# Attention denominators from pairwise sums, paired gathers and two-group router logits in a fused attention and mixture-of-experts layer

### What is the reference?

```python
# attention, per batch entry: n = 1024 tokens, 2 heads of 64
sim = jnp.einsum('bhid,bhjd->bhij', q, k)          # q, k are RMS-normed
attn = jax.nn.softmax(sim, axis=-1)
out = jnp.einsum('bhij,bhjd->bhid', attn, v)
...
# mixture of experts: 64 experts, top 2; up (32x32 -> 64x64), gelu, down (64x64 -> 32x32)
logits = x_flat @ W_router.T                       # x_flat: 128 x 1024 (up), 128 x 4096 (down) per core
vals, idx = jax.lax.top_k(logits, top_k)
probs = jax.nn.softmax(vals, axis=-1)
Ag = A[idx]
Bg = B[idx]
Y = jnp.einsum('nkoi,nij,nkpj->nkop', Ag, xs, Bg)
out = jnp.einsum('nkop,nk->nop', Y, probs)
```

### What was edited?

Five things change. (1) VectorE adds the probabilities of key tiles 2i and 2i+1 (`dsum`, 8 additions of 128x1024 fp32), and a slot of `pT` is freed by that addition and by `values`. (2) `den` has two steps per half in place of eight; each does two sums and two heads in four groups of 32 output partitions, and `den_pick` adds the two groups of a head. (3) Two gathers, from rows 0 to 63 and 64 to 127, are issued next to each other once two banks are free. (4) The router's logits add even and odd terms in two halves of the output partitions, and VectorE adds the halves. (5) `PROGRAM` is ordered anew; the fillers `keep` (matmuls on blank data) stand elsewhere.

```diff
@@ PROGRAM (parts)
-norm1.0.0 norm1.0.1 xnT.0.0 keep.0.2 norm1.1.0 qkv.0.0 setup.0.0 norm1.1.1 ...
+norm1.0.0 norm1.0.1 norm1.1.0 xnT.0.0 keep.0.2 setup.0.0 qkv.0.0 norm1.1.1 ...
...
+... values.0.6 tables.0.3 den.0.0 den.0.1 dcopy.0.0 scores.1.0 tables.0.4 scores.1.1 tables.0.5 sel.0.0
+values.0.7 tables.0.6 ocopy.0.0 back.0.0 scores.1.2 oT.0.0 dsum.1.0 wo.0.0 scores.1.3 norm_y.0.0 values.1.0 scores.1.4 norm_y.0.1 dsum.1.1 values.1.1
+scores.1.5 norm_y.0.2 values.1.2 den.1.0 values.1.3 scores.1.6 norm_y.0.3 norm2.0.0 norm2.0.1 scores.1.7 norm2.0.2 norm2.0.3 xt.0.0 values.1.4
+dsum.1.2 logits.0.0 dsum.1.3 den.1.1 top2.0.0 prob.0.0 dcopy.1.0 values.1.5 values.1.6 x_bd.0.0 route.0.0 values.1.7 ...
+... turn_a.0.2 turn_a.0.3 norm2.1.0 keep.1.7 stage1.0.3 ...
+end.1.2 keep.1.1 end.1.3 end.1.4
@@ banks: both of a pair of gathers are taken where the even one stands
+    if _step in ("gather_b", "gather_a"):
+        _fills = [] if _i % 2 else [(_step, _r, _i), (_step, _r, _i + 1)]
@@ ScalarE, scores and dcopy
-                        act.wait_ge(S["den_filled"], NTH["den", before[0], before[1]])
+                        act.wait_ge(S["pairs_summed"], NTH["dsum", before[0], before[1] // 2])
-                    act.wait_ge(S["den_filled"], T * (r + 1))
+                    act.wait_ge(S["den_filled"], 2 * (r + 1))
@@ VectorE
+                setup(V.tensor_tensor(den_pick[:, :], ident[:, 0:DH:D1], ident[:, DH:P:D1], ALU.add))
-                emptied(V.tensor_copy(lg[:, :], filled(stage_name, r, 0)[0:HT, 0:E]))
+                bank = filled(stage_name, r, 0)
+                chain.then(V.tensor_copy(lg_odd[:, :], bank[half(1), 0:E]))
+                emptied(V.tensor_tensor(lg[:, :], bank[half(0), 0:E], lg_odd[:, :], ALU.add))
+                elif step == "dsum":
+                    n = T * r + 2 * i
+                    dve.wait_ge(S["probs_ready"], n + 2)
+                    if r == 1:
+                        dve.wait_ge(S["den_filled"], 1 + i // 2)
+                    V.tensor_tensor(psums[:, i, :, :], pT[:, n % SLOTS, :, :], pT[:, (n + 1) % SLOTS, :, :], ALU.add).then_inc(S["pairs_summed"], 1)
@@ TensorE
-                        last = M(bank[half(h), :], vv[:, i, DH * h:DH * h + DH] if step == "values" else ones[:, :], pT[:, n % SLOTS, h, :],
-                                 start=first, stop=final)
+                elif step == "den":
...
+                    pe.wait_ge(S["pairs_summed"], TH * r + 2 * i + 2)
+                    for odd in range(2):
+                        for h in range(HEADS):
+                            to = D1 * (HEADS * odd + h)
+                            last = M(bank_at(DEN_BANK)[to:to + D1, :], ones[:, :], psums[:, 2 * (i % 2) + odd, h, :], start=i == 0, stop=i == 1)
+                    last.then_inc(S["den_filled"], 1)
-                        last = M(bank[0:HT, 0:E], xt[:, t4, HT * t2h:HT * t2h + HT], wup[:, t, :], start=(t == 0), stop=(t == T - 1))
+                        last = M(bank[half(t % 2), 0:E], xt[:, t4, HT * t2h:HT * t2h + HT], wup[:, t, :], start=(t < 2), stop=(t >= T - 2))
+                    free(step, r, i)
+                    for up in range(2):
+                        close(M(ring_bank(step, r, i + up), hot_up[r][half(up), :, :, :].rearrange("e s k g -> e (s k g)"), up_tab[table][half(up), at:at + BANK],
+                                start=True, stop=True))
-                        last = M(bank[0:HT, 0:E], h_cols[r][:, o, :], wdn[:, o, :], start=(o == 0), stop=(o == D1 - 1))
+                        last = M(bank[half(o % 2), 0:E], h_cols[r][:, o, :], wdn[:, o, :], start=(o < 2), stop=(o >= D1 - 2))
```

More of the change, by code:

```diff
@@ L72 @@
 for _word in """
[L73 to L88, removed]
@@ L89 @@
-dgather_a.1.3 end.0.1 dstage1.1.1 end.0.2 dstage1.1.2 dstage2.1.0 end.0.3 dstage2.1.1 dstage1.1.3 dstage2.1.2 dstage2.1.3 end.0.4 end.1.0 end.1.1
-end.1.2 end.1.3 end.1.4
+norm1.0.0 norm1.0.1 norm1.1.0 xnT.0.0 keep.0.2 setup.0.0 qkv.0.0 norm1.1.1 qkv.0.1 squares.0.0 qkv.0.2 qkv.0.3 squares.0.1 rms.0.0 xnT.0.1 qkv.0.4
+qkv.0.5 parts.0.0 squares.0.2 kT.0.0 qT.0.0 qkv.0.6 tables.0.0 qkv.0.7 squares.0.3 rms.0.1 scores.0.0 scores.0.1 scores.0.2 values.0.0 parts.0.1
+scores.0.3 values.0.1 tables.0.1 kT.0.1 dsum.0.0 tables.0.2 values.0.2 dsum.0.1 qT.0.1 values.0.3 scores.0.4 scores.0.5 scores.0.6 values.0.4
@@ new lines @@
+center.0.0 scores.0.7 dsum.0.2 values.0.5 dsum.0.3 values.0.6 tables.0.3 den.0.0 den.0.1 dcopy.0.0 scores.1.0 tables.0.4 scores.1.1 tables.0.5 sel.0.0
+values.0.7 tables.0.6 ocopy.0.0 back.0.0 scores.1.2 oT.0.0 dsum.1.0 wo.0.0 scores.1.3 norm_y.0.0 values.1.0 scores.1.4 norm_y.0.1 dsum.1.1 values.1.1
+scores.1.5 norm_y.0.2 values.1.2 den.1.0 values.1.3 scores.1.6 norm_y.0.3 norm2.0.0 norm2.0.1 scores.1.7 norm2.0.2 norm2.0.3 xt.0.0 values.1.4
+dsum.1.2 logits.0.0 dsum.1.3 den.1.1 top2.0.0 prob.0.0 dcopy.1.0 values.1.5 values.1.6 x_bd.0.0 route.0.0 values.1.7 x_bd.0.1 slotp.0.0 gather_b.0.0
@@ new lines @@
+ocopy.1.0 sel.1.0 gather_b.0.1 gather_b.0.2 back.1.0 oT.1.0 gather_b.0.3 wo.1.0 norm_y.1.0 gather_a.0.0 gather_a.0.1 stage1.0.0 norm_y.1.1 stage1.0.1
+norm_y.1.2 norm_y.1.3 turn_a.0.0 stage1.0.2 gather_a.0.2 turn_a.0.1 gather_a.0.3 turn_a.0.2 turn_a.0.3 norm2.1.0 keep.1.7 stage1.0.3 stage2.0.0
+gelu.0.0 stage2.0.1 norm2.1.1 norm2.1.2 stage2.0.2 cols.0.0 gelu.0.1 norm2.1.3 gelu.0.2 xt.1.0 logits.1.0 cols.0.1 cols.0.2 stage2.0.3 top2.1.0
+prob.1.0 route.1.0 x_bd.1.0 gelu.0.3 slotp.1.0 gather_b.1.0 gather_a.1.0 gather_a.1.1 gather_b.1.1 cols.0.3 gather_b.1.2 dlogits.0.0 dlogits.0.1
@@ new lines @@
+x_bd.1.1 dlogits.0.2 dlogits.0.3 gather_b.1.3 top2.0.1 stage1.1.0 stage1.1.1 turn_a.1.0 stage1.1.2 route.0.1 gather_a.1.2 gather_a.1.3 turn_a.1.1
+turn_a.1.2 turn_a.1.3 prob.0.1 dgather_b.0.0 dgather_b.0.1 dgather_b.0.2 dgather_b.0.3 stage2.1.0 spread.0.0 gelu.1.0 stage2.1.1 dstage1.0.0
+dstage1.0.1 cols.1.0 stage1.1.3 stage2.1.2 dstage1.0.2 gelu.1.1 cols.1.1 dstage1.0.3 gelu.1.2 cols.1.2 stage2.1.3 gelu.1.3 cols.1.3 dgather_a.0.0
+dgather_a.0.1 dgather_a.0.2 dgather_a.0.3 dlogits.1.0 dlogits.1.1 dlogits.1.2 dlogits.1.3 dstage2.0.0 top2.1.1 dstage2.0.1 prob.1.1 dstage2.0.2
@@ L91 @@
+route.1.1 dstage2.0.3 end.0.0 end.0.1 spread.1.0 dgather_a.1.0 dgather_a.1.1 dgather_b.1.0 dgather_a.1.2 dgather_b.1.1 dgather_b.1.2 dgather_b.1.3
+dgather_a.1.3 dstage1.1.0 end.0.2 dstage1.1.1 dstage1.1.2 dstage1.1.3 dstage2.1.0 dstage2.1.1 dstage2.1.2 end.0.3 end.0.4 dstage2.1.3 end.1.0 end.1.1
+end.1.2 keep.1.1 end.1.3 end.1.4
 """.split():
@@ L129 @@
     _seen[_step] = NTH[_step, _r, _i] = _seen.get(_step, 0) + 1
[L130 to L147, removed]
+    _fills = [(_step, _r, _i)]
+    if _step in ("gather_b", "gather_a"):
+        _fills = [] if _i % 2 else [(_step, _r, _i), (_step, _r, _i + 1)]
+    _taken = []
+    for _key in _fills:
+        _banks = []
+        if _step == "scores":
+            _banks = [[0, 1], [2, 3]][_i % 2]
+        elif _step == "dstage2":
+            _banks = [] if _i else min([[0, 1], [2, 3], [4, 5]], key=lambda pair: max(_released[b] for b in pair))
+        elif emptiers(*_key):
+            if _step != "dlogits" or _i == 0:
+                _free = [4, 5] if _first < _at < _last else [0, 1, 2, 3, 4, 5]
+                if _at > PROGRAM.index(("dcopy", 1, 0)):
+                    _free.append(DEN_BANK)
+                _banks = [min([b for b in _free if b not in _taken], key=lambda b: _released[b])]
+            if _step != "dlogits" or _i == DLOGITS - 1:
+                CLOSED[_step, _r, 0 if _step == "dlogits" else _key[2]] = len(CLOSED) + 1
+        if _banks:
+            BANKS[_key] = _banks
+            BEFORE.setdefault((_step, _r, _i), []).extend(_user[b] for b in _banks if b in _user)
+            for _b in _banks:
+                _user[_b], _released[_b] = _key, max(_at, _place[EMPTIED_AT.get(_step, lambda r, i: (_step, r, i))(_r, _key[2])])
+            _taken += _banks
@@ L148 @@
+    if (_step, _r, _i) in BEFORE:
+        BEFORE[_step, _r, _i] = list(dict.fromkeys(BEFORE[_step, _r, _i]))
     _fill = fill_emptied_by(_step, _r, _i)
@@ L167, in build_program @@
         gqk, gcol = sb("gqk", [P, C]), sb("gcol", [P, 1])
-        ones = sb("ones", [P, DH])
+        ones, den_pick = sb("ones", [P, D1]), sb("den_pick", [P, HEADS])
         wup = sb("wup", [P, T, E])
@@ L202, in build_program @@
         den = sb("den", [P, BANK])
+        psums = sb("psums", [P, 4, HEADS, BANK])
         rden = sb("rden", [P, TH, HEADS])
@@ L221, in build_program @@
         gamma_rows = ydn[1][:, 0:2, :]
-        lg = sb("lg", [HT, E])
+        lg, lg_odd = [sb(name, [HT, E]) for name in ("lg", "lg_odd")]
         m8, i8, idx = sb("m8", [HT, 8]), sb("i8", [HT, 8], U32), sb("idx", [HT, 2])
@@ L258, in build_program @@
                  "norm1_ready", "norm1_by_A", "norm1_by_D", "squares_ready", "squares_summed", "scaled_ready", "hi_ready",
```

(33 more changed lines are left out.)

### Where does the old version spend its time?

The page is one execution under the profiler, slowest core; times in us unless marked ns, Lnnn a source line. Parts: engine busy times, 40 slices in busy tenths (PEclk is TensorE's granted clock), DMA queues, the critical chain, the costliest instruction groups (busy, mean ns, idle before and its releaser), DMA issues.

```text
span 164.8 us, 4894 instructions; the slowest of 8 cores (162.8 to 164.8 us)
## 1 busy us (share of the span) xinstructions
PE 135.1 (82%) x2108; PEld 80.1 (49%) x2108; DVE 103.7 (63%) x332; ACT 82.0 (50%) x128; POOL 9.8 (6%) x13
## 2 busy tenths in 40 slices
PE   0049678999999999969999989899799999689600
PEld 0025332332245223532565666456777999678600
DVE  0487679899216890565686757998816725156481
ACT  3043686762524455992135469986738801452110
POOL 4000000019500000000000000000000000000300
PEclk9999999999999999995999999999999999999985
DMA  5899994000000000000000000000000000000202
GB/s 95 202 276 213 220 230 203 4 0 0 0 0 4 0 0 2 0 0 4 2 0 4 0 4 0 0 4 0 4 4 4 6 0 8 4 4 4 51 16 66
DMA packets 2853, 6.75 MB, mean 41 GB/s; under 512 B 784, under 2 KB 1424, under 8 KB 2448
## 3 DMA queue, kind: packets, MB, share of 16 engines
q1 hardware_dynamic: 2256, 6.05, 15.1%
q10 hardware_dynamic: 576, 0.40, 1.4%
HBM read 5.92 MB, written 0.52 MB: 39 GB/s over the span
## 4 chain that ended last, share of the span: by engine, by line
PE 72%; DVE 9%; ACT 8%; issue 4%; DMA 3%; SPq 0%; DVEq 0%; ACTq 0%
PE psum L847 17%; PE psum L909 7%; PE psum L834 7%; PE psum L992 5%; PE psum L942 5%; PE psum L976 5%; PE psum L933 5%; PE psum L921 4%; DMA xin<-in_x 3%; PE psum L815 3%; PE psum L956 2%; PE psum L966 1%; ACT x_bd L362 1%; PE psum L854 1%; PE psum L925 1%
## 5 line engine op out<-in xcount | busy, mean ns | idle before, releaser
L404 ACT ACTIVATE pT<-psum,shift,exp_scale 128x1024 f32<-128x1024 f32 x16 | 19.2, 1205 | 20.4 <-PE psum L834 20.4
L847 PE MATMUL psum<-pT,early 128*64 128x512 f32 x64 | 17.7, 653 | 0.0
L847 PE MATMUL psum<-pT,ones 128*64 128x512 f32 x64 | 16.8, 610 | 0.7 <-ACT pT L404 0.7
L909 PE MATMUL psum<-up_tab,hot_up 64*128 64x512 f32 x32 | 14.5, 642 | 0.0
L992 PE MATMUL psum<-late 64*32 64x32 f32 x512 | 9.2, 193 | 1.6 <-issue 1.6
L362 ACT ACTIVATE x_bd<-xt 32x256 f32<-32x256 f32 x16 | 10.3, 642 | 0.2
L699 DVE STREAM_TRANSPOSE early<-psum 128x512 f32<-128x512 f32 x8 | 8.2, 1054 | 3.4 <-PE psum L909 3.3
L808 PE MATMUL psum<-cst,xn 128*128 128x128 f32 x8 | 1.7, 350 | 10.4 <-ACT xn L376 10.4
L992 PEld LDWEIGHTS psum<-late 64*32 64x32 f32 x512 | 8.7, 110 | 2.7 <-issue 2.5
L454 ACT ACTIVATE rows_a<-psum,slot_prob 128x512 f32<-128x512 f32 x8 | 5.5, 688 | 8.3 <-PE psum L909 7.4
L921 PEld LDWEIGHTS psum<-early,x_bd 64*64 64x64 f32 x256 | 8.0, 135 | 3.2 <-issue 2.3
(11 more groups left out here) (153 smaller groups left out, 235.1 us busy)
## 6 DMA issues: line engine op xcount, KB each, us to landing
late<-in_a_down SPq DMA_DIRECT2D x2, 512.0 KB, 11.8
late<-in_b_down SPq DMA_DIRECT2D x2, 512.0 KB, 15.5
wdn<-in_w_down SPq DMA_DIRECT2D x1, 1024.0 KB, 18.0
xin<-in_x SPq DMA_DIRECT2D x4, 128.0 KB, 5.1
up_tab<-in_a_up SPq DMA_DIRECT2D x1, 512.0 KB, 6.4
up_tab<-in_b_up SPq DMA_DIRECT2D x1, 512.0 KB, 9.4
out<-ydn SPq DMA_DIRECT2D x4, 128.0 KB, 2.4
cst<-in_shape_consts SPq DMA_DIRECT2D x1, 272.0 KB, 16.0
```

The source lines that it names most:

```text
L404: A.activation(pT[:, n % SLOTS, :, :].rearrange("p h q -> p (h q)"), bank_pair(step, r, i), ACT.Exp, bias=shift[:, 0:1], scale=exp_scale[: ...
L847: last = M(bank[half(h), :], vv[:, i, DH * h:DH * h + DH] if step == "values" else ones[:, :], pT[:, n % SLOTS, h, :], start=first, stop=f ...
L909: close(M(begin(step, r, i), hot_up[r][rows, :, :, :].rearrange("e s k g -> e (s k g)"), up_tab[table][rows, at:at + BANK], start=True, st ...
```

### How fast was the old version?

| What | Before |
|---|---|
| Time, median of 3 runs | 167.25 us |
| The profiled execution's own time / its span on the slowest core | 166.56 / 164.8 us |
| Busy over the span: TensorE matmul, VectorE, ScalarE | 135.1, 103.7, 82.0 us |
| Busy from 30 to 70 us: TensorE, VectorE | 40.0, 24.1 us |
| Busy from 70 to 102 us: TensorE, VectorE | 29.5, 22.4 us |
| Chain that ended last: TensorE, VectorE, ScalarE | 72%, 9%, 8% |
| Mean granted TensorE clock of that core | 0.974 |

### What was expected?

The prediction took TensorE to bound the kernel where the change acts. Gains of 4 us from attention, 4 from 70 to 102 us, 2 around the first and 2 from the last router sum, about 12, gave 155 us, range 149.5 to 160.5.

### Did it help?

Faster: a run takes 5.6% less time than it did.

| | Before | After |
|---|---|---|
| Time, median | 167.23 us (4 runs) | 157.74 us (156.98 to 159.28, 4 runs) |
| Ratio to before, 95% interval | | 0.944, 0.937 to 0.952 |
| Span of the slowest core in the profiled execution | 164.8 us | 155.9 us |
| Busy: TensorE matmul, VectorE, ScalarE | 135.1, 103.7, 82.0 us | 117.0, 113.1, 80.9 us |
| Chain that ended last: TensorE, VectorE, ScalarE | 72%, 9%, 8% | 46%, 26%, 12% |

TensorE lost 18.1 us of busy time and 9.5 us of it reached the end. First the groups of the kernel after: TensorE's by shape, with busy us and mean ns of one, then idle before.

The account below looks back on a forecast made before the run.

Parts of the forecast that it names:

- The TensorE terms: Matmul time TensorE loses: denominators about 10 us, gathers 5.5, router sums 4; about 19 us in all, less some 2 of fillers.
- Whether four groups of 32 columns overlap: Denominators' four steps of four matmuls: 4 us if the column groups overlap as the halves do, 7 to 8 if only two do.
- The additions: Eight additions on VectorE of about 1.3 us each, 10.3 us on top of 24.1 busy from 30 to 70 us.
- the router's two added copies: Cost of the split router logits: two copies added to each router, 0.25 us each.
- 4 us from attention: Attention, 30 to 70 us: shrinks by about 4 us, not 10, because VectorE's own work becomes the floor.
- The floor that the forecast itself gave: Stretch from 30 to 70 us: VectorE's own 34.4 us of work, additions included, limit how far it can shrink.
- 4 us from 70 to 102 us, by the gathers and for want of a stretch at the lower clock: Stage from 70 to 102 us: 4 us gained from paired gathers and no stretch at the lower clock.
- 2 us around the first router sum: Around the first router sum: 2 us of the total gain.
- 2 us from the last router sum: Last router sum falls from 3.88 us to about 2; its route to the down tables follows it, so 2 us gained.
- The way to the other side: Attention: exponentials wait for VectorE's additions, scores and values stall TensorE, its clock falls; 169 us, slower given chance 0.04.

### Why was the prediction right on the time, and where its sum was off?

The forecast was 155 us, 149.5 to 160.5, from a gain of about 12 us; measured were 157.74 us and a gain of 9.5. The main cause is TensorE time taken out where TensorE set the pace: its busy time fell from 135.1 to 117.0 us. Two parts show it when they alone are undone: with the denominators back on TensorE the kernel took 164.3 us (the first gather came 3.7 us later), and with the router's logits in one group 160.2 us. With each gather issued by itself it took 162.1 us, but that shows less: the gathers' busy time rose only from 9.3 to 10.8 us, against 14.5 before, since in the new order gathers stand next to each other and overlap all the same, and 1.5 us of the loss are one later product at a lower clock. The new order without these parts took 169.7 to 172.0 us, so it didn't bring the gain by itself; the new parts in the old order were not run.

- The TensorE terms held in sum. About 19 us of matmuls were to go, less some 2 of fillers; 18.1 us of busy time went. The denominators were put at 10 us, from pairs of 0.9 us, and gave 12.2. Whether four groups of 32 columns overlap was left open; they do: one step's four matmuls took 1.06 us, and the denominators fell from 16.8 to 4.6 us.
- The additions held: 1.3 us each were forecast, 1.255 measured. Of the router's two added copies of 0.25 us each one was wrong: a copy (0.23 us) and an addition (0.22) took the place of one copy (0.22).
- "4 us from attention": 3.4 us to the first gather, but the closeness is luck. The new order puts two value products ahead of that gather and one short step behind it; with the same work in both, the attention gained about 6 us, an estimate. The floor that the forecast itself gave, 34.4 us of VectorE's work in a stretch of 40, left 5.6 and not 4. The reason given, that VectorE's own work becomes the floor, is right for a part of the stretch. With the additions cut to an eighth the kernel gained 2.8 us, but up to 39.5 us nothing moved: there TensorE's matmuls and the exponentials set the pace. Of what VectorE lost behind that, 1.4 us reached the first gather.
- "4 us from 70 to 102 us, by the gathers and for want of a stretch at the lower clock": the size was right (4.2 us), by luck, and the reason wrong. Issuing the gathers singly cost 0.7 us of that stage, not 4. The stretch at the lower clock did not go away: before, the clock was 0.55 of full speed, near the 1.2 GHz level, from 74.7 to 78.2 us, behind a TensorE that had waited 1.4 us for ScalarE; after, it was 0.75 from 63.3 to 70 us, behind 2.03 us without work that end 0.1 us after ScalarE's copy of the transposed tokens. It cost the slowest core about 1.6 us both times: one core of eight kept the full clock in either kernel, and took 1.94 us in place of 3.50 for the same two products before, and 5.0 in place of 6.65 from the first router sum to the first gather after. That core after had the same 2.04 us without work, so the wait alone does not decide it. What left this stage are the last two value products, 3.43 us long before, which the new order puts ahead of the first gather.
- "2 us around the first router sum" is a term that was mis-sized: the stage got 1.3 us shorter. Putting the long sum back moved it by 0.3 us alone. TensorE was busy 8.8 of the 13 us from 90 to 103 us after the change, VectorE 11.5 and ScalarE 11.2: what TensorE saves there is waited away. Gathers issued singly cost 2.5 us in this stage, 1.5 of them by the clock.
- "2 us from the last router sum": 1.8 us by the two traces, 1.85 with that sum put back. Hardly anything runs beside it, and VectorE waits 1.4 us for its result, so all of it shows.
- Missing from the sum was the end: from the last router sum on the kernel takes 1.8 us more than before (29.0 to 30.8). TensorE's unexplained gaps grew there from 2.1 to 3.0 us, and a wait of 1.5 us for ScalarE's copies of the second half's tables is new. That such gaps turn on the number of instructions ahead is shown: 36 matmuls of eight columns, put at the start where TensorE is idle, left the stages between the first gather and the last router sum as they were, moved the first gap by 36 records, and raised all gaps of this last stage from a median of 2.95 to 3.8 us over the cores, and the stage itself, with the router sum, from 32.9 to 34.3.
- The way to the other side that the forecast named, exponentials that wait for VectorE's additions until TensorE's clock falls, showed in two of its steps and did not weigh: one exponential waited 1.15 us for an addition, but with the additions cut to an eighth it started no earlier, and the clock did fall, but that cost 1.6 us, as much as before.

The Trainium skill's "TensorEngine Tiling (Array Packing)", section "Key Properties", says that tiles load weights and multiply independently of each other; the four matmuls in 1.06 us agree.

### What carries over to other kernels?

Price a saving on the bounding engine stage by stage: it pays in full where the other engines wait for it (1.85 of 1.85 us in the last router sum), and hardly at all where two other engines are busier (0.3 of as much in the first). Sums that a matmul with ones makes can move to a VectorE with idle time and be finished in four column groups, but they go onto its fixed order, so look at what stands behind them there. When a kernel's last stage moves though nothing in it changed, look for gaps that no wait explains before looking for a cause in the change.

### What did the runs show of the hardware that was not expected?

TensorE stopped for up to 1.8 us between short matmuls without a wait that the profile shows. In the kernel with the denominators on TensorE the records of matmuls from one gap to the next of its last stage count 127, 253, 127 and 128, each with its weight load; here the last 128 took 2.21 us:

```profile
148.87 2.21 PE psum L1004 x128
151.09 1.79 issue
```

With 36 more matmuls at the start the first gap of that stage stands 36 records earlier, behind 124 in place of 160. The page of the changed kernel has a queue that fits them, 16 packets of 16 KB on a queue of the kind instruction:

```profile
q8 instruction: 16, 0.26, 0.7%
```

The Trainium skill's "Runtime: NRT & Kernel Launch", section "Instruction fetch mechanics", says that an engine's instructions are fetched in blocks of 16 KiB, 256 instructions, and that crossing a block's end is mostly hidden. The block agrees with the 256 instructions between gaps. If the gaps are such crossings, their cost is not hidden here, where those ahead of the last matmuls add up to 5.1 us on one core, and the measurement decides. That the gaps are waits for such a block is argued from these rows; shown is that they stand at fixed places in TensorE's stream of instructions.
